# A clamp rewritten as a paired maximum, and a root seed placed in PSUM

### What is the reference?

```python
def l2norm(t):
    return t / jnp.maximum(jnp.linalg.norm(t, axis=-1, keepdims=True), 1e-12)

def ffn_layer(x, g, bln, W1, b1, W2, b2):
    mu = x.mean(-1, keepdims=True)
    var = ((x - mu) ** 2).mean(-1, keepdims=True)
    xn = (x - mu) / jnp.sqrt(var + 1e-05) * g + bln
    hg = xn @ W1 + b1
    a, gate = jnp.split(hg, 2, -1)
    return a * jax.nn.gelu(gate, approximate=False) @ W2 + b2

for i in range(DEPTH):   # attn_layer: q, k = l2norm(q) * qs, l2norm(k) * ksc, rotary, windowed softmax
    x = attn_layer(shift_tokens(x), Wqkv[i], q_scale[i], k_scale[i], Wo[i]) + x
    x = ffn_layer(shift_tokens(x), ln_g[i], ln_b[i], W1[i], b1[i], W2[i], b2[i]) + x
```

### What was edited?

The sums of squares get a second column per sum, which holds the constant 1e-24 and is written once; the clamp becomes a reduction by maximum over each pair. ScalarE writes the FFN norm's root seed into the mean's columns of the bank "mu" 0 instead of into `ff_w`, and reads it there for the square; VectorE's second refinement step reads it there. TensorE's wait for that bank changes from the first step's signal (`ff_weighed`) to the second's (`ff_rooted`). The order of instructions on each engine is the same.

```diff
             elif user == "mu":
-                e.wait_ge(s.ff_weighed, c[1] + 1)
+                e.wait_ge(s.ff_rooted, c[1] + 1)
...
-    e.tensor_reduce(b.ss[:, col:col + 16], sq, AX_X, ALU.add).then_inc(s.sq_summed, 1)
+    e.tensor_reduce(b.ss[:, col:col + 16, 0], sq, AX_X, ALU.add).then_inc(s.sq_summed, 1)
...
-    e.tensor_scalar(b.nx[:, :], b.ss[:, :], 1e-24, None, ALU.max).then_inc(s.clamped, 1)
+    e.tensor_reduce(b.nx[:, :], b.ss[:, :, :], AX_X, ALU.max).then_inc(s.clamped, 1)
...
-    e.activation(w, w, ACT.Exp, bias=b.ff_consts[:, 1:2], scale=-0.5).then_inc(s.ff_seeded, 1)
+    seed = work_bank(b, k, "mu", 0)[:, 0:N_TOK]
+    e.activation(seed, w, ACT.Exp, bias=b.ff_consts[:, 1:2], scale=-0.5).then_inc(s.ff_seeded, 1)
     e.wait_ge(s.ff_seeded, k.c[1] + 1)
-    e.activation(b.ff_sq[:, :], w, ACT.Square, scale=2.0).then_inc(s.ff_squared, 1)
+    e.activation(b.ff_sq[:, :], seed, ACT.Square, scale=2.0).then_inc(s.ff_squared, 1)
...
-    e.scalar_tensor_tensor(w, a, 3.0, w, ALU.subtract, ALU.mult).then_inc(s.ff_rooted, 1)
+    e.scalar_tensor_tensor(w, a, 3.0, work_bank(b, k, "mu", 0)[:, 0:N_TOK], ALU.subtract, ALU.mult).then_inc(s.ff_rooted, 1)
...
-        b.ss, b.rs = sb("ss", [P, 4 * HEADS]), sb("rs", [P, 4 * HEADS])
+        b.ss, b.rs = sb("ss", [P, 4 * HEADS, 2]), sb("rs", [P, 4 * HEADS])
...
+                dve.memset(b.ss[:, :, 1:2], 1e-24)
```

### Where does the old version spend its time?

One profiled execution on the slowest core, in us unless ns is written; L12 is line 12 of the kernel. 1 busy time (PEld: TensorE's weight loads), 2 busy tenths in 40 slices (PEclk: granted clock), 3 DMA queues, 4 the chain that ended last, 5 costly groups with the idle time before them and its releaser, 6 DMA issues.

```text
span 3302.6 us, 153819 instructions
## 1 busy us (share of the span) xinstructions
PE 3102.4 (94%) x65675; PEld 2395.8 (73%) x66148; DVE 2803.1 (85%) x4033; ACT 2755.6 (83%) x4817; POOL 2572.1 (78%) x2557
## 2 busy tenths in 40 slices
PE   8998789999999998999999999999999999999997
PEld 6886467777777776777777777777777777677776
DVE  6886788889988888889889888889998888888994
ACT  5665688889998888899888888889998888888886
POOL 3433887888888887888888888888888888788882
PEclk9999999999999999999999999999999999999999
DMA  1000222323332222233323223323332222322221
GB/s 46 29 3 32 72 64 75 83 61 77 78 81 68 77 75 63 74 78 76 78 66 83 70 61 77 79 62 83 78 78 71 74 74 58 93 70 59 71 75 52
DMA packets 140216, 224.66 MB, mean 68 GB/s; under 512 B 29456, under 2 KB 41360, under 8 KB 139152
## 3 DMA queue, kind: packets, MB, share of 16 engines
q1 hardware_dynamic: 139536, 214.78, 25.3%
HBM read 21.72 MB, written 4.19 MB: 8 GB/s over the span
## 4 chain that ended last, share of the span: by engine, by line
PE 85%; issue 6%; POOL 5%; DVE 2%; ACT 1%; POOLq 0%; DVEq 0%; ACTq 0%
PE bank L953 11%; PE bank L1019 11%; PE bank L1035 10%; PE bank L905 9%; PE bank L978 7%; PE bank L1365 7%; PE bank L906 7%; PE bank L997 5%; PE bank L904 4%; PE bank L1378 3%; PE bank L363 2%; PE bank L343 2%; PE bank L328 2%; POOL rotbuf L1282 1%; POOL rotbuf L1296 1%
## 5 line engine op out<-in xcount | busy, mean ns | idle before, releaser
L1282 POOL TENSOR_TENSOR rotbuf<-mbuf 128x512 f32<-128x512 f32 x768 | 975.8, 1276 | 311.0 <-PE bank L953 273.2
L1296 POOL TENSOR_TENSOR rotbuf<-rotbuf,rs 128x512 f32<-128x512 f32 x768 | 789.5, 1049 | 7.5
L1171 DVE TENSOR_TENSOR mbuf<-bank,table 128x512 f32<-128x512 f32 x768 | 523.3, 681 | 222.2 <-ACT sq L1061 189.5
L1172 DVE TENSOR_TENSOR mbuf<-bank,table 128x512 f32<-128x512 f32 x768 | 522.0, 680 | 0.0
L953 PE MATMUL bank<-ident,rotbuf 128*128 128x128 f32 x3072 | 471.4, 281 | 39.5 <-POOL rotbuf L1296 19.0
L1019 PEld LDWEIGHTS bank<-probs_t,vbuf 64*64 64x64 f32 x24576 | 393.3, 135 | 147.3 <-issue 147.3
L905 PE MATMUL bank<-weights,inputs 128*128 128x512 bf16 x1152 | 440.4, 382 | 38.0 <-issue 17.2
L1306 POOL TENSOR_TENSOR probs<-probs,rden 128x1024 f32<-128x1024 f32 x192 | 365.2, 1902 | 139.4 <-DVE rden L1248 139.3
L1061 ACT ACTIVATE sq<-bank 128x512 f32<-128x512 f32 x768 | 446.2, 595 | 27.9 <-PE bank L906 18.3
L1153 DVE TENSOR_REDUCE ss<-sq 128x16 f32<-128x1024 f32 x384 | 463.6, 1207 | 0.0
L906 PE MATMUL bank<-weights,inputs 128*128 128x512 bf16 x1152 | 440.0, 382 | 1.1 <-issue 1.1
(11 more groups left out here) (118 smaller groups left out, 5774.8 us busy)
## 6 DMA issues: line engine op xcount, KB each, us to landing
vbuf<-v_stage SPq DMA_DIRECT2D x1152, 128.0 KB
vbuf<-v_stage SPq DMA_DIRECT2D x576, 64.0 KB
stage<-in_wqkv SPq DMA_DIRECT2D x36, 256.0 KB, 2.8
weights<-in_wo SPq DMA_DIRECT2D x6, 512.0 KB, 4.7
out_t<-weights SPq DMA_DIRECT2D x1, 2048.0 KB, 6.3
weights<-out_t SPq DMA_DIRECT2D x1, 2048.0 KB, 8.6
out_t<-weights SPq DMA_DIRECT2D x16, 128.0 KB, 2.0
wffn<-in_w SPq DMA_DIRECT2D x6, 341.0 KB, 4.5
```

The source lines that it names most:

```text
L1171: e.tensor_tensor(b.m1[:, u % 2, :].rearrange("p (h s d) -> p h s d", h=8, s=2), pj, cos, ALU.mult)
L1172: e.tensor_tensor(b.m2[:, u % 2, :].rearrange("p (h s d) -> p h s d", h=8, s=2), pj[:, :, ::-1, :], sin, ALU.mult).then_inc(s.pj_free, 1)
L1282: e.tensor_tensor(b.rot[:, u, :], b.m1[:, u % 2, :], b.m2[:, u % 2, :], ALU.add).then_inc(s.rotated, 1)
L1296: e.tensor_tensor(v, v, r, ALU.mult).then_inc(s.scaled, 1)
```

### How long did it take before?

| what | value |
| --- | --- |
| time, median of 3 | 3304.71 us (3296.84 to 3305.41) |
| profiled execution, its own time | 3304.44 us |
| span of the profile | 3302.6 us |
| TensorE (PE) busy | 3102.4 us, 94% |
| VectorE (DVE) busy | 2803.1 us, 85% |
| ScalarE (ACT) busy | 2755.6 us, 83% |
| GpSimd (POOL) busy | 2572.1 us, 78% |
| chain that ended last | PE 85%, issue 6%, POOL 5%, DVE 2%, ACT 1% |

### What was predicted before the run?

The prediction took TensorE to set the pace, busy 3102 of 3303 us. A later bank release adding 0.34 us in each of 96 slots, 33 us, was lowered to 27 us, giving 3332 us, range 3306 to 3348 us.

### Faster or slower?

The kernel now needs 0.81% more time.

The changed kernel takes 3326.57 us (median of four runs, 3323.7 to 3334.1) against 3305.06 us of the kernel before (four runs, 3296.84 to 3306.55). The ratio is 1.0081, with a 95% interval of 1.0066 to 1.0096: the change makes the kernel slower, by 22 to 32 us by this interval and by 21.5 us by the two medians. The profiled execution's span is 3322.3 us against 3302.6 us before.

A forecast was written before the change was run, and what follows sets the result against it.

The forecast's parts named there:

- The release lies on the path: TensorE, ahead of the first transpose: the mean's bank stays taken until the root's second step, 0.34 us of stall per slot.
- The sum: TensorE's stalls for the mean's bank: 0.34 us per slot times 96 is 33 us, taken as 27 us.
- discount: In TensorE's stalls: slots where it waits for GpSimd later may swallow a part, so 33 us becomes 27 us.
- VectorE's saving: On VectorE: clamp from 931 ns to 0.3 us, root's second step from 576 ns to 0.41 us, together some 75 us.
- Where the saving goes: On VectorE: the saved time becomes a longer wait ahead of the FFN residual, 46.4 us in all before.
- The way it could have ended faster: VectorE's freed 0.6 us per slot lets rotary products free projection banks earlier, release hidden: about 3285 us; faster 0.12.

### Why was the prediction right, and where a step missed?

**The main cause.** The PSUM bank that holds the FFN norm's mean and variance is next taken over by TensorE for a transpose. TensorE now has to wait until VectorE's second step of the root has read it, instead of the first. The trace shows TensorE waiting 37.0 us in 88 of the 96 slots for the second step, where it waited 9.3 us in 10 slots for the first. With that one wait moved and nothing else changed, the kernel took 3348.18 us against 3307.8 us, ratio 1.0125; with VectorE's FFN residual moved behind the root in the changed kernel, so that the release came earlier, the wait fell to 4.7 us and the time to 3303.88 us, ratio 0.9990. The same move made the kernel before faster too, 3297.84 against 3306.26 us, so that some 5 us of the cost may remain. The whole change measured 3326.57 us, ratio 1.0081; 3332 us with a range of 3306 to 3348 was forecast.

**The release lies on the path: right.** The forecast took the end of the second step and 0.1 us of signalling against the end of the value products and got 0.34 us of stall per slot. After the change 78 slots show 0.30 us each, and the transpose starts 0.06 us after the second step's end, so the signalling was put somewhat high. That the two steps cannot start earlier, as the residual ahead of them on VectorE waits for TensorE, was right too: moving it behind them brought the release forward.

**The sum: right in size, with a discount that was not worked out.** The forecast took 0.34 us in all 96 slots, 33 us, and lowered it to 27, because waits for GpSimd might swallow a part. TensorE's wait for the bank grew by 27.7 us: 0.30 us in 78 slots, and 4.3 us together in ten slots that had already waited 0.9 us each for the first step and that the forecast did not set apart; in 8 slots it did not wait for the second step. GpSimd did swallow a part, 3.7 us (its waits fell from 19.0 to 15.3 us). The medians differ by 21.5 us, and the ratio's interval gives 22 to 32 us. That 27 lies in it is in part luck, as the size of the discount was a guess.

**VectorE's saving: right.** Some 75 us were forecast and 75.6 us were measured. The clamp was estimated at 0.3 us and takes 286 ns; the second step was put at 0.41 us and takes 421 ns.

**Where the saving goes: the wrong place.** The forecast said that it becomes a longer wait ahead of the FFN residual. That wait did not change (46.4 to 46.3 us). The clamp's part, 62 us, stands one wait earlier, ahead of the centring (the subtraction of the mean): VectorE is now idle there for 69.2 us, all for the mean, where it was idle for 8.7. The forecast had read that the centring could not start sooner, and did not draw the conclusion that VectorE would stand right there. Nothing of this part reached the end: with the paired clamp alone the kernel took 3308.43 us against 3307.8, ratio 1.0003 (0.9992 to 1.0015).

The second step's part did count, once the release hung on that step, and the forecast had it in its 0.41 us. With the release moved and the step left at 589 ns the kernel took 3348.18 us; with the seed in PSUM, the step at 421 ns and the old clamp it took 3332.06 us.

**The way it could have ended faster: it did not happen.** Projection banks freed earlier were to give TensorE back some 20 us of waiting for VectorE's rotary products, 12.1 and 6.8 us in two rows of its waits. These are 12.1 and 6.6 us after the change.

### What carries over to other kernels?

Before an operand is put into a spare corner of a buffer that another engine is waiting for, read how much later the buffer comes free and what its next user is doing at that moment: here 0.30 us of waiting in most of 96 slots outweighed 75 us of work saved on VectorE. The 62 us saved by the shorter clamp were worth nothing, as the next instruction on VectorE then waited for TensorE, which sets the pace, so look first at what the instruction behind the shortened one waits for. When a release comes late, see what stands ahead of it in its engine's order: with the FFN residual moved behind the root, the changed kernel was as fast as the kernel before (ratio 0.9990). Then make the same move in the kernel before: it gained 8 us by itself, which a comparison with the unmoved kernel alone would hide.

### What did the runs show of the hardware?

The clamp by `tensor_scalar` was no 931 ns of work; it ended with GpSimd's instruction. GpSimd and VectorE in one slot of the kernel before (GpSimd's row is two additions of the same shape):

```profile
1052.10 2.51 POOL L1282 TENSOR_TENSOR rotbuf<-mbuf 128x512 f32<-128x512 f32 x2 [1.46 <-PE bank L953]
```

```profile
1052.48 0.94 DVE L1184 TENSOR_SCALAR newton_x<-ss 128x64 f32<-128x64 f32 x1
```

Half of 2.51 us after 1052.10 is 1053.36, and the clamp ended at 1053.42. In all 96 executions it ended 0.05 us after the addition on GpSimd that was running when it started. It took 234 to 1049 ns, and 234 ns in the one case where only 0.18 us of that addition were left. The paired reduction takes 285 to 289 ns in the same place. The Trainium skill, page "SBUF — State Buffer", section "Who interferes with whom", says that `tensor_scalar` can take a pair of ports that VectorE shares with GpSimd, held by one of them for a whole instruction, and that `tensor_reduce` on trn2 never contends for it. The two spreads agree with that.

The second step of the root behaves alike. With both operands in SBUF it took 424 to 1198 ns, and where it took more than 430 ns it ended 0.28 us after GpSimd's scaling (line 1296) that ran when it started. With one operand in PSUM it took 420 to 422 ns. The same section of the Trainium skill says that a VectorE instruction with two SBUF inputs contends with a GpSimd instruction that reads SBUF. The trace agrees. So both edits take away the long executions. In the kernel before these were off the path (the shorter clamp alone gave a ratio of 1.0003), and for the second the price was the later release of the bank.
